# Layer norms without a mean: centred output and feed-forward weights, x1 from PSUM, a row factor for its norm, the gate in PSUM

## The diff under test

The mean over the features is taken out of the weights once, in the prologue. Each row of W_O, of weight and of lora_V (these two as they lie on chip) has its mean subtracted, and b_O too; y and z then have mean zero, and their norms are one factor per row. The feed-forward weight, lora_U and gate_w are also centred along their input axis, by a matmul with a matrix of 1/128, so x1 goes to them neither centred nor scaled. The gate's logits get 1/std of x1 as the scale of the exponential; z is left unscaled, and the epsilon of its norm is multiplied by var(x1)+eps. In the loop:

- y is not copied out of PSUM; statistics and x1 = y * rstd + x read extra_ps, in one instruction per tile, and extra_ps is held until x1 is made.
- x1 itself is transposed, not a normed copy.
- the gate and low-rank projection are not copied out; extra_ps is held until u is made, with 1/sum and the exponential multiplied in one instruction per tile.
- the addition of epsilon goes from VectorE to GpSimd; z's centring on GpSimd is gone.
- the order of calls on all four engines is laid anew. VectorE's z statistics come one body earlier; project_z moves ahead of the scores of pair 1; probs_v of pairs 2 and 3 moves into the next body.

```diff
+    mean_w = sb("mean_w", [P, P]) ...
+    if first(b) and p == 3:                       # TensorE, project_qk
+        pe.wait_ge(ffn_rows_centred, 1)
+        nc.tensor.matmul(o_ps[:, 0:D + TG], mean_w[:, :], ffn[:, F_W:F_W + D + TG], start=True, stop=True)
+        nc.tensor.matmul(o_ps[:, D + TG:D + TG + 1], mean_w[:, :], bias[:, B_O:B_O + 1],
+                         start=True, stop=True).then_inc(ffn_means_projected, 1)
...
-    project_v(i, 0, free=latest(i, (2, tg_copied, i - 1), (0, xt_lo_ready, i + 1)))
+    project_v(i, 0, free=latest(i, (2, u_ready, i - 1), (0, xt_lo_ready, i + 1)))
...
-    project_v(i, 3, free=latest(i, (1, y_copied, i), (0, v_copied[2], i + 1)))
+    project_v(i, 3, free=latest(i, (1, x1_ready, i), (0, v_copied[2], i + 1)))
...
-    last = nc.scalar.activation(gate_exp[:, j, :], tg[:, j, E * R:TG], ACT.Exp,
-                                bias=gate_neg_max[:, j:j + 1],
+    last = nc.scalar.activation(gate_exp[:, j, :], extra_ps[:, j * TG + E * R:(j + 1) * TG],
+                                ACT.Exp, bias=gate_neg_max[:, j:j + 1],
+                                scale=rstd[LN_X1][:, j:j + 1],
...
     last.then_inc(mean_var_ready[ln], 1)          # VectorE, ln_stats
-    dve.wait_ge(mean_var_ready[ln], count)
-    nc.vector.tensor_scalar(var_eps[ln][:, :], mean_var[ln][:, :, 1], EPS, None,
-                            ALU.add).then_inc(var_eps_ready[ln], 1)
...
-    def copy_y(b):
-        dve.wait_ge(y_transposed, b + 1)
-        nc.vector.tensor_copy(y[:, :], extra_ps[:, 0:T]).then_inc(y_copied, 1)
     def stats_y(b):
-        dve.wait_ge(y_copied, b + 1)
-        ln_stats(LN_Y, y, b + 1)
+        dve.wait_ge(y_transposed, b + 1)
+        ln_stats(LN_Y, extra_ps, b + 1)
     def residual_x1(b):
         dve.wait_ge(rstd_ready[LN_Y], b + 1)
-        ln_apply(LN_Y, y, y).then_inc(y_normed, 1)
-        dve.wait_ge(y_normed, b + 1)
         after(dve, out_ready, b)
-        nc.vector.tensor_tensor(x1[:, :], y[:, :], x_tiles(b), ALU.add).then_inc(x1_ready, 1)
+        for j in range(NT):
+            last = nc.vector.scalar_tensor_tensor(tile(x1, j), tile(extra_ps, j), rstd[LN_Y][:, j:j + 1],
+                                                  x_tile(b, j), ALU.mult, ALU.add)
+        last.then_inc(x1_ready, 1)
-    def norm_x1(b): ...                           # ln_apply(LN_X1, x1n, x1)
-    def copy_tg(b): ...                           # tg <- extra_ps
     def gate_max(b):
-        nc.vector.tensor_reduce(gate_neg_max[:, :], tg[:, :, E * R:TG], AX.X, ALU.max, negate=True)
+        nc.vector.tensor_reduce(gate_max_raw[:, :], <extra_ps, gate columns>, AX.X, ALU.max, negate=True)
+        nc.vector.tensor_tensor(gate_neg_max[:, :], gate_max_raw[:, :], rstd[LN_X1][:, :], ALU.mult)
     def apply_gate(b):
-        for j in range(NT):
-            last = nc.vector.tensor_scalar(gate[:, j, :], gate_exp[:, j, :], gate_inv[:, j:j + 1], None, ALU.mult)
         for j in range(NT):
-            last = nc.vector.tensor_tensor(<u tile j>, <tg tile j>, <gate tile j, broadcast>, ALU.mult)
+            last = nc.vector.scalar_tensor_tensor(<u tile j>, <extra_ps, tile j>, gate_inv[:, j:j + 1],
+                                                  <gate_exp tile j, broadcast>, ALU.mult, ALU.mult)
...
     def ln_rstd(ln, count):                       # GpSimd
+        pool.wait_ge(mean_var_ready[ln], count)
+        nc.gpsimd.tensor_tensor(var_eps[ln][:, :], mean_var[ln][:, :, 1], eps[:, :], ALU.add)   # z_eps for z
         nc.gpsimd.tensor_tensor(rstd[ln][:, :], var_eps[ln][:, :], neg_half[:, :], ALU.pow)
+        if ln == LN_X1:
+            nc.gpsimd.tensor_tensor(z_eps[:, :], var_eps[ln][:, :], eps[:, :], ALU.mult)
     def norm_z(b):
-        nc.gpsimd.tensor_tensor(tiles(z[:, :]), tiles(z[:, :]), per_tile(mean_var[LN_Z][:, :, 0]), ALU.subtract)
```

More of the change, by code:

```diff
@@ L74, in transformer_layer @@
         neg_half = sb("neg_half", [P, NT])
+        eps = sb("eps", [P, NT])
+        mean_w = sb("mean_w", [P, P])
+        neg_mean_w = sb("neg_mean_w", [P, P])
+        w_o_mean = sb("w_o_mean", [P, PAIRS])
+        ffn_mean = sb("ffn_mean", [P, 2])
         x_all = sb("x_all", [P, B * NT * D])
@@ L129, in transformer_layer @@
         bias_scaled = sem("bias_scaled")
+        means_ready = sem("means_ready")
+        w_o_mean_summed = sem("w_o_mean_summed")
+        w_o_mean_ready = sem("w_o_mean_ready")
+        w_o_centred = sem("w_o_centred")
+        ffn_mean_summed = sem("ffn_mean_summed")
+        ffn_mean_ready = sem("ffn_mean_ready")
+        ffn_rows_centred = sem("ffn_rows_centred")
+        ffn_means_projected = sem("ffn_means_projected")
         w_hi_ready = {n: sem(f"w_hi_ready_{n}") for n in "qkvo"}
         w_lo_ready = {n: sem(f"w_lo_ready_{n}") for n in "qkvo"}
-        ffn_scaled = sem("ffn_scaled")
+        ffn_ready = sem("ffn_ready")
         qk_projected = sem("qk_projected")
@@ L309, in probs_v @@
                     after(pe, *free)
+                if first(b) and p == 0:
+                    pe.wait_ge(ffn_ready, 1)
                 cols = slice(p % 2 * T, (p % 2 + 1) * T)
@@ L337, in transpose_y, with transpose_x1 @@
                 transpose_tiles(extra_ps, yt).then_inc(y_transposed, 1)
[L339 removed]
+            def transpose_x1(b, free):
                 after(pe, *free)
[L341 to L342 removed]
+                pe.wait_ge(x1_ready, b + 1)
+                transpose_tiles(extra_ps, x1).then_inc(x1_transposed, 1)
             def project_tg(b, free):
                 if first(b):
[L346 removed]
+                    pe.wait_ge(ffn_ready, 1)
                 after(pe, *free)
@@ L571, in body @@
                     qk_hi(i, 2)
+                    copy_v(i, 0)
+                if live(i, 1):
+                    exponentials(i - 1, 7, 0)
+                    exponentials(i - 1, 7, 1)
+                if live(i, 0):
                     copy_v(i, 1)
@@ L593, in body @@
                 if live(i, 0):
+                    qk_hi(i, 3)
+                    exponentials(i, 1, 1)
+                    exponentials(i, 1, 0)
+                if live(i, 1):
+                    attention_hi(i - 1, 3)
+                if live(i, 0):
+                    copy_probs_t(i, 0)
+                    qk_hi(i, 4)
+                    copy_v(i, 2)
+                    copy_probs_t(i, 1)
+                    exponentials(i, 2, 1)
+                    exponentials(i, 2, 0)
+                    exponentials(i, 3, 0)
                     qk_hi(i, 5)
-                    copy_probs_t(i, 1)
-                    exponentials(i, 2, 0)
-                    exponentials(i, 2, 1)
+                    exponentials(i, 3, 1)
                 if live(i, 1):
@@ L663, in xt_low, with w_o_means, centre_ffn_rows, centre_ffn_columns @@
                     weight_lo("v", every, w_hi_ready, w_lo_ready)
+            def w_o_means():
+                dve.wait_ge(w_loaded["o"], 16)
+                nc.vector.tensor_reduce(w_o_mean[:, :], stage["o"][:, :].rearrange("p (n e) -> p n e", e=D),
+                                        AX.X, ALU.add).then_inc(w_o_mean_summed, 1)
+                dve.wait_ge(w_o_mean_summed, 1)
+                nc.vector.tensor_scalar(w_o_mean[:, :], w_o_mean[:, :], 1.0 / D, None,
+                                        ALU.mult).then_inc(w_o_mean_ready, 1)
+            def centre_ffn_rows():
+                dve.wait_ge(bias_loaded, 16)
+                dve.wait_ge(ffn_loaded, 16)
+                pieces = (slice(F_W, F_W + D), 1.0), (slice(F_V, F_V + D), LORA_SCALE)
+                for n, (cols, scale) in enumerate(pieces):
+                    last = nc.vector.tensor_reduce(ffn_mean[:, n:n + 1], ffn[:, cols], AX.X, ALU.add)
+                last.then_inc(ffn_mean_summed, 1)
+                dve.wait_ge(ffn_mean_summed, 1)
+                nc.vector.tensor_scalar(ffn_mean[:, :], ffn_mean[:, :], 1.0 / D, None,
+                                        ALU.mult).then_inc(ffn_mean_ready, 1)
+                dve.wait_ge(ffn_mean_ready, 1)
+                for n, (cols, scale) in enumerate(pieces):
+                    last = nc.vector.tensor_scalar(ffn[:, cols], ffn[:, cols], ffn_mean[:, n:n + 1], scale,
+                                                   ALU.subtract, ALU.mult)
+                last.then_inc(ffn_rows_centred, 1)
+            def centre_ffn_columns():
+                dve.wait_ge(ffn_means_projected, 1)
+                nc.vector.tensor_tensor(ffn[:, F_W:F_W + D + TG], ffn[:, F_W:F_W + D + TG],
+                                        o_ps[:, 0:D + TG], ALU.subtract)
+                nc.vector.tensor_tensor(bias[:, B_O:B_O + 1], bias[:, B_O:B_O + 1],
+                                        o_ps[:, D + TG:D + TG + 1], ALU.subtract).then_inc(ffn_ready, 1)
             def qk_lo(b, p):
@@ L678, in qk_lo @@
                     weight_lo("k", late, w_hi_ready, w_lo_ready)
+                    w_o_means()
+                if first(b) and p == 2:
+                    centre_ffn_rows()
```

(74 more changed lines are left out.)

270 lines of the change are left out of this document (106 added, 164 removed).

## What the kernel has to compute

```python
def _layernorm(x, eps=1e-05):
    return (x - mean(x)) / sqrt(var(x) + eps)          # over the last axis

def attn(x):
    Q, K, V = x @ W_Q + b_Q, x @ W_K + b_K, x @ W_V + b_V      # per head
    probs = softmax(Q K^T / sqrt(64))
    return (probs V) @ W_O + b_O

def ffn(x):                                             # E = 8 experts, R = 16
    gate = softmax(x @ gate_w.T)
    t = einsum('nh,erh->ner', x, lora_U)
    return x @ weight.T + (1 / 16) * einsum('ne,eor,ner->no', gate, lora_V, t)

x = x + _layernorm(attn(_layernorm(x)))
x = x + _layernorm(ffn(_layernorm(x)))
```

## Baseline

| what | value |
|---|---|
| time, median of 3 | 1256.75 us |
| the profiled execution's own time, and its span | 1255.58 us, 1253.8 us |
| busy share PE, DVE, ACT, POOL | 96%, 90%, 83%, 57% |
| chain that ended last, by engine | PE 63%, DVE 25%, issue 7%, POOL 3% |
| paces of TensorE in the chain, shortest in steady running | 4 transposes of probabilities 0.44 us, 12 score matmuls 0.91 us, 8 of probabilities by V 0.94 us, one of Q or K 0.12 us, one of V 0.23 us, 12 of the output projection 1.56 us |
| feed-forward in the chain | gate and low-rank projection 0.46 us, z projection 0.88 us |
| tail: from the last output projection's end to the end of the span | 1231.6 to 1253.8 us |

### One profiled run, no edit

The page is one execution under the profiler, slowest core; times in us unless marked ns, Lnnn a source line. Parts: engine busy times, 40 slices in busy tenths (PEclk is TensorE's granted clock), DMA queues, the critical chain, the costliest instruction groups (busy, mean ns, idle before and its releaser), DMA issues.

```text
span 1253.8 us, 33748 instructions
## 1 busy us (share of the span) xinstructions
PE 1200.7 (96%) x10496; PEld 967.9 (77%) x10496; DVE 1124.9 (90%) x3305; ACT 1039.4 (83%) x3465; POOL 712.7 (57%) x805
## 2 busy tenths in 40 slices
PE   5999999999999999999999999999999999999994
PEld 4777787777787787887778787778887777887773
DVE  6799999999999999999999999999999999999993
ACT  6888888888888888889888888888889888889881
POOL 2456655666655666655666555666555566556552
PEclk9999999999999999999999999999999999999997
DMA  6000000000000000000000000000000000000000
GB/s 209 1 2 6 6 4 0 4 4 4 4 4 0 4 4 4 4 3 1 4 4 4 4 0 4 4 4 4 4 0 4 4 4 4 4 0 4 4 5 9
DMA packets 9925, 10.96 MB, mean 9 GB/s; under 512 B 816, under 2 KB 9392, under 8 KB 9904
## 3 DMA queue, kind: packets, MB, share of 16 engines
q1 hardware_dynamic: 9904, 10.70, 2.6%
HBM read 6.50 MB, written 4.19 MB: 9 GB/s over the span
## 4 chain that ended last, share of the span: by engine, by line
PE 63%; DVE 25%; issue 7%; POOL 3%; ACT 1%; DVEq 1%; DMA 0%; POOLq 0%; ACTq 0%
PE o_ps L313 15%; PE st_ps L287 14%; PE st_ps L297 13%; DVE neg_max L684 7%; DVE y L644 4%; PE qk_ps L259 3%; PE qk_ps L261 3%; PE qk_ps L260 3%; POOL probs L894 3%; DVE probs_t L696 3%; PE extra_ps L238 3%; DVE stats L631 2%; PE extra_ps L273 2%; PE extra_ps L274 2%; PE extra_ps L275 2%
## 5 line engine op out<-in xcount | busy, mean ns | idle before, releaser
L894 POOL TENSOR_TENSOR probs<-probs,inv_sum 128x512 f32<-128x512 f32 x512 | 529.7, 1040 | 490.8 <-DVE inv_sum L691 490.8
L494 ACT ACTIVATE probs<-st_ps,neg_max 128x256 f32<-128x256 f32 x1024 | 475.7, 478 | 20.0 <-DVE neg_max L684 15.5
L684 DVE TENSOR_REDUCE neg_max<-st_ps 128x2 f32<-128x512 f32 x512 | 337.5, 679 | 25.6 <-PE st_ps L287 22.9
L297 PE MATMUL st_ps<-ident,probs 128*128 128x128 f32 x2048 | 294.2, 279 | 13.6 <-POOL probs L894 13.5
L297 PEld LDWEIGHTS st_ps<-ident,probs 128*128 128x128 f32 x2048 | 223.5, 141 | 74.5 <-issue 36.5
L313 PE MATMUL o_ps<-probs_t,v_sb 128*64 128x256 f32 x2048 | 256.3, 387 | 0.1
L502 ACT COPY probs_t<-st_ps 128x512 f32<-128x512 f32 x256 | 151.4, 592 | 79.9 <-PE st_ps L297 79.7
L494 ACT ACTIVATION_READ_ACCUMULATOR probs<-st_ps,neg_max 128x1 f32 x1024 | 212.5, 208 | 0.0
L313 PEld LDWEIGHTS o_ps<-probs_t,v_sb 128*64 128x64 f32 x2048 | 132.9, 136 | 73.3 <-issue 5.5
L287 PE MATMUL st_ps<-k_hi,q_hi 64*128 64x256 f32 x1024 | 174.5, 329 | 13.2 <-DVE probs_t L696 6.3
L696 DVE COPY probs_t<-st_ps 128x512 f32<-128x512 f32 x256 | 173.8, 679 | 11.8 <-PE st_ps L297 11.7
(11 more groups left out here) (90 smaller groups left out, 2341.3 us busy)
## 6 DMA issues: line engine op xcount, KB each, us to landing
out<-x_all SPq DMA_DIRECT2D x32, 128.0 KB, 1.7
x_all<-in_x SPq DMA_DIRECT2D x1, 3840.0 KB, 17.5
stage_v<-in_w_v SPq DMA_DIRECT2D x1, 512.0 KB, 4.5
stage_o<-in_w_o SPq DMA_DIRECT2D x1, 512.0 KB, 6.9
stage_q<-in_w_q SPq DMA_DIRECT2D x1, 384.0 KB, 4.9
stage_k<-in_w_k SPq DMA_DIRECT2D x1, 384.0 KB, 5.8
x_all<-in_x SPq DMA_DIRECT2D x2, 128.0 KB, 3.3
ffn<-in_ffn_w SPq DMA_DIRECT2D x1, 196.0 KB, 7.0
```

Of the source, the lines that this page charges most:

```text
L297: last = nc.tensor.transpose(st_ps[p % 2][h][:, s * T + j * P:s * T + (j + 1) * P], probs[p % N_PROBS][h][:, j, s * P:(s + 1) * P], ident[ ...
L494: last = nc.scalar.activation(probs[n][h][:, j, :], st_ps[p % 2][h][:, j * T:(j + 1) * T], ACT.Exp, bias=neg_max[n][h][:, j:j + 1], accum_ ...
L684: nc.vector.tensor_reduce(neg_max[p % N_PROBS][h][:, :], st_ps[p % 2][h][:, :].rearrange("p (j s) -> p j s", j=NT), AX.X, ALU.max, negate= ...
L894: nc.gpsimd.tensor_tensor(probs[n][h][:, :, :], probs[n][h][:, :, :], inv_sum[n][h][:, :].unsqueeze(2).to_broadcast([P, NT, T]), ALU.mult) ...
```

## A guess before measuring

The prediction took TensorE and VectorE to share the limit at 37.8 us per item. From 1256.8 us it took 34 off for the loop and 3 for the tail, added 3 for the prologue: 1223 us, range 1202 to 1250.

## Measured

Run time went down by 2.3%.

The change makes the kernel faster: 1227.28 us, median of four runs (1226.82 to 1228.23), against 1256.47 us for the kernel before, also the median of four. The ratio is 0.9771, with a 95% interval of 0.9754 to 0.9788.

A forecast was written before the change was run, and what follows sets the result against it.

The forecast's parts named there:

- The way, and the main cause: Steady loop: 4 us net per item leave VectorE, which shares the limit; new order puts matmuls behind the extra_ps holds.
- What of the work: Chain through y, its statistics and x1: about 2 us per item go by dropping copy, norm, addition and an epsilon.
- The bound by TensorE: Steady loop: TensorE's real work is 36 to 37 us per item, so at most 1 to 1.8 us can be won.
- The mis-sized term: Steady loop: 1.1 us per item gained, over 31 items -34 us, with part of the slack lost to extra_ps holds.
- The price in the prologue: Prologue before the loop: centring the weights adds about 3 us.
- The end: Tail after the loop: one item's serial chain, which loses about 3 us.
- The way to the other side: Loop: extra_ps holds and GpSimd's queued epsilon make TensorE wait 0.5 us more per item, 1272 us; chance of slower 0.12.

## Afterwards

### Why the prediction was right, and where its sizes were off

- **The way, and the main cause.** The forecast was that work taken off VectorE shortens an item, since VectorE and TensorE shared the limit, and that the new order of calls is there to hide the longer holds of PSUM. The first half is shown, and it is the main cause of the gain. With the new arithmetic and the old order (the gate still copied out of PSUM) the kernel took 1229.0 us, 27.9 us less than the kernel before beside it; the new kernel takes 1227.3 us, and the runs of the two overlap. With the new order and the old arithmetic, but for x1's norm, it took 1297.6 us, 41 us more than before. The work is the cause, and the new order alone is a loss. In the kernel before TensorE waited 0.31 us per item for GpSimd's scaling of the probabilities, which stood behind y's path on VectorE, and 0.16 us for VectorE's copies; neither wait is listed in the new kernel or in the one with the old order. The second half was not needed: the hold of y's PSUM bank fits into the old order at no cost that shows. Whether the hold of the gate's bank would is open.
- **What of the work.** The forecast put about 2 us of the saving on the chain, most of it in y's path. In the old order, y's part alone (statistics and x1 straight from PSUM, in one instruction per tile) took the item from 37.80 to 37.20 us, the rest without y's part to 37.51 us, both to 36.93 us. In the new kernel, putting y's copy, norm and addition back raised the time to 1254.7 us, with 0.84 us per item in which TensorE's scores wait for a copy behind y's path in VectorE's queue. In the old order y's part alone removes the wait for the scaling. y's part is about two thirds of the gain in the old order; in the new one the gain can't be had without it.
- **The bound by TensorE.** It was argued that only 1 to 1.8 us per item can be won, since TensorE has 36 to 37 us of real work per item behind a busy share of 96%. The sum of paces was a fair guide, towards its upper end: with the old order and the new arithmetic the chain of waits is 96% TensorE, at 36.93 us per item. Leaving out GpSimd's scaling of the probabilities altogether, in one run whose output is not normalised, brought the new kernel's item only from 36.87 to 36.70 us. So what TensorE needs depends on the order of its calls, 36.93 us in the old one and at most 36.70 us in the new one. In all, a reduction of 3.3 us in VectorE's busy time per item (35.0 to 31.7) became 0.93 us of time; the rest is now VectorE's idle time.
- **The mis-sized term.** "I take 1.1 us per item gained" was too much. It measured 0.93 us per item in the recurrence of the chain and 28.1 us over the 31 intervals, where -34 us was forecast. That miss of 6 us is more than the whole distance between 1223 and 1227.3 us; a part is hidden, as the medians lie 29.2 us apart and the two profiled spans 28.2 us. VectorE's saving was put at 4 us per item and measured 3.3 us. The reason given for staying under the bound was slack lost to the holds of extra_ps (the shared PSUM bank). No wait of TensorE for a hold is listed in the new kernel from 400 to 696 us; the 0.17 us that could be found went to GpSimd's scalings, and the old order, with y's hold in, runs at TensorE's own pace of 36.93 us.
- **The price in the prologue.** The forecast of +3 us was put down to the centring of the weights. The start, up to the first projected output, did grow by 4.1 us, from 69.3 to 73.4 us. But the old order with all of that centring starts at 69.9 us, only 0.6 us later than before, and without y's part at 70.2 us. Yet the old order with y's part alone has the same centring and starts at 74.4 us. So the centring need not cost more than 0.6 to 0.9 us, and that 4.1 us lie near the 3 us forecast is luck as far as the reason goes. What parts the starts at 69.9 and 74.4 us is TensorE's pace: in the second a matmul of Q or K takes 0.21 us instead of 0.12 us up to 22.4 us, the same again from about 36 to 39.3 us, and the two are then 4.1 us apart. In the new kernel slow stretches and waits for rounded weights stand side by side, and its 4.1 us were not divided between them.
- **The end.** -3 us was forecast, -4.2 us measured: from the last write of the projected output to the end of the span it is 18.0 us, from 22.2 us. The serial chain of one item has lost the copies, the two norms and a subtraction on z. That these are the reason was not tested by itself; it fits that the old order with y's part alone ends in 21.2 us, without y's part in 19.6 us, with both in 18.7 us.
- **The way to the other side.** The holds of PSUM and the epsilon queued on GpSimd could have cost TensorE 0.5 us per item, for 1272 us. y's hold costs nothing that shows, as the item of the old order with y's hold is at TensorE's own pace. The gate's hold was never run apart from the new order; in the new kernel, with both holds, the item is no longer than that and no wait of TensorE for x1 or u is listed. The 1297.6 us of the new order with the old arithmetic are another way to the slow side, which the forecast did not name: there the scores wait for VectorE's copies of probabilities.

### What to carry to other kernels

A busy share of 96% on TensorE did not mean that nothing else counts: sum the paces of its matmuls in the chain of waits per loop turn, and compare with the period. Here the sum, 36 to 37 us, bounded what work taken off other engines could bring in this loop at 1 to 1.8 us of 37.80, and 0.87 to 0.93 us came. Take that work first from the path the chain runs through: y's part gave about twice as much per microsecond of VectorE's busy time as the rest. An order of calls fits one amount of work: the order made for the light arithmetic was 41 us slower with nearly all of the heavy arithmetic than the old order was. And the shares of the chain by engine (35% VectorE, 34% TensorE, 12% GpSimd) did not tell how much was left to win: without most of GpSimd's work an item became about 0.2 us shorter.

### What the runs showed of the hardware that was not expected

The norm of y before took 1.44 us per item in the chain, but 0.6 us for the same two instructions in the tail. The kernel before around it, VectorE first, then GpSimd, from the timeline:

```profile
639.83 1.51 DVE L644 TENSOR_SCALAR y<-y,mean_var,rstd 128x128 f32<-128x128 f32 x2
```

```profile
639.22 2.04 POOL L894 TENSOR_TENSOR probs<-probs,inv_sum 128x512 f32<-128x512 f32 x2
```

GpSimd's two scalings run from 639.22 to 641.26 us; VectorE's two norms, SBUF to SBUF, begin inside the first and end at 641.34 us, when the second is over. The second norm alone is listed with 1.08 us, its record covering all of the second scaling. Over the whole run the same instruction takes

```profile
L644 DVE TENSOR_SCALAR y<-y,mean_var,rstd x64: 342/516/1078, 73.3 to 1235.3; 128x128 f32<-128x128 f32 x64
```

and where y's old path stands in the new order, where only GpSimd's two-element instructions fall beside it,

```profile
L665 DVE TENSOR_SCALAR y<-y,mean_var,rstd x64: 337/342/347, 77.2 to 1237.3; 128x128 f32<-128x128 f32 x64
```

(shortest, median, longest in ns). The instruction that replaced it has one operand in PSUM. With the old order and the new arithmetic it ran beside three scalings of GpSimd and was not held up:

```profile
627.77 0.59 DVE L774 SCALAR_TENSOR_TENSOR x<-extra_ps,rstd,x_all 128x128 f32<-128x128 f32 x2
```

```profile
626.76 3.21 POOL L966 TENSOR_TENSOR probs<-probs,inv_sum 128x512 f32<-128x512 f32 x3
```

So some 0.9 of the 1.5 us were a wait behind GpSimd and not work, and y's part of the change removed it together with the work. How much of the 0.60 us of period is owed to each wasn't separated. The wait is not needed for the loss, though: where y's old path stands in the new order the norms are never held up, and the whole gain is lost all the same. The Trainium skill's page "SBUF — State Buffer", section "Who interferes with whom", says that a VectorE instruction in a mode that uses two ports, or one with two inputs in SBUF beside a GpSimd instruction that reads SBUF, shuts out GpSimd and is shut out by it for a whole instruction, while one with a single SBUF input outside these modes doesn't contend. The trace agrees for the unblocked x1. The norm that was held up has one tensor as its input, so it would be the first case; no trace here lists its mode. The second case is seen in a small instruction: the new kernel's product of the gate's maximum with x1's factor, two elements per partition from two SBUF operands.

```profile
603.21 0.47 DVE L786 TENSOR_TENSOR gate_neg_max<-gate_max_raw,rstd 128x2 f32<-128x2 f32 x1
```

```profile
601.63 2.04 POOL L948 TENSOR_TENSOR probs<-probs,inv_sum 128x512 f32<-128x512 f32 x2
```

It ends at 603.68 us, with GpSimd's scaling (603.67 us), and has a median of 472 ns over the run and a shortest of 160 ns: the smallest of instructions can be held up this way.
